# Expert items multiplied in fp32, the last two item groups moved among the first MLP products, and the weight loads reordered

### What does this kernel compute?

```python
x = x + experts(layernorm(x))
x = x + mlp(layernorm(x))

def experts(h):                       # ctx: 4 matrices W[e] of 256 x 256, used three times
    e = minimum(clip(tok, 0, 12499) // 3125, 3)
    g = silu(h @ W[e].T); u = h @ W[e].T
    return (g * u) @ W[e].T           # so z = h @ W.T once, y = (silu(z) * z) @ W.T
def mlp(h):                           # Wg, Wu: 2048 x 256, Wd: 256 x 2048
    inter = gelu_tanh(h @ Wg.T) * (h @ Wu.T)
    return inter @ Wd.T
```

### What does the change do?

The items' products become single fp32 matmuls: the expert matrices, the transposed item inputs and the transposed gated values are copied by ScalarE as fp32 and no longer split, so the low parts of VectorE for them are gone. The addresses of experts and tiles are computed once per engine. The order of the items' steps is written out anew: the last group's second half (`transpose_a(5)`, `item_out(5)`, its residual) stands among the products of the first MLP pair. The decoding of the first codes stands earlier on VectorE and GpSimd. The codes are loaded in three parts (pair 0; pairs 1 to 3; pairs 4 to 7), the scales right behind the first two, and the down codes ahead of the third part.

```diff
-        cT_hi = sb("cT_hi", [P, KT, EF], f32r)
-        cT_lo = sb("cT_lo", [P, KT, EF], f32r)
+        cT = sb("cT", [P, KT, EF], fp32)
+        item_hT = sb("item_hT", [P, 2, KT, 2 * P], fp32)
+        item_aT = sb("item_aT", [P, 2, KT, 2 * P], fp32)
...
+        def expert_cols(engine, code):
+            return [engine.snap(expert_of(code, i) * D) for i in range(ITEMS)]
+
+        def tile_of_item(engine, code):
+            return [engine.snap(tile_of(code, i)) if i else 0 for i in range(ITEMS)]
...
+            load_codes(0, 0, EARLY)
+            load_scales(0, 0, EARLY)
+            load_codes(1, EARLY, NPAIR // 2)
+            load_scales(1, EARLY, NPAIR)
             sp.dma_start(d_sc[:, :, :], down_s.rearrange("(h p) b -> p h b", p=P)).then_inc(s_dsc, 16)
             for j in range(TT):
                 sp.wait_ge(s_x[j], 16)
-            load_codes(1)
             sp.wait_ge(src_ps, 1)
             sp.dma_start(d_pk[:, :].rearrange("p (h c) -> p h c", h=KT),
                          down_w.rearrange("(h p) c -> p h c", p=P)).then_inc(s_dpk, 16)
+            load_codes(2, NPAIR // 2, NPAIR)
...
             gather(7)
+            shift_gu_scales(0, 0, EARLY)
+            dequant_gu(0)
             inv_std(3)
             inv_std(4)
...
             def item_in(s):
-                pe.wait_ge(ih_lo_ok, s + 1)
+                pe.wait_ge(ih_ok, s + 1)
                 if s >= 2:
                     pe.wait_ge(a_ready, s - 1)
                 for i in items(s):
                     c = pos(i)
-                    rows = slice(item_slot(s) + c * P, item_slot(s) + (c + 1) * P)
-                    cols = ds(expert_of(code, i) * D, D)
-                    mm = products(ps_z[s % 2][:, c * D:(c + 1) * D],
-                                  [(hT_hi[:, kt, rows], hT_lo[:, kt, rows],
-                                    cT_hi[:, kt, cols], cT_lo[:, kt, cols]) for kt in range(KT)])
+                    for kt in range(KT):
+                        mm = nc.tensor.matmul(ps_z[s % 2][:, c * D:(c + 1) * D],
+                                              item_hT[:, s % 2, kt, c * P:(c + 1) * P], cT[:, kt, ds(expert[i], D)],
+                                              start=kt == 0, stop=kt == KT - 1, skip_group_check=True)
                 mm.then_inc(z_ready, 1)
...
             def gate_up(n):
...
+                    if n == 0:
+                        pe.wait_ge(a_ready, GROUPS - 1 + m)
+                    if n == 0 and m == 1:
+                        transpose_a(GROUPS - 1)
+                    if n == 1:
+                        pe.wait_ge(a_ok if m else ih_ok, GROUPS)
...
-            for s in range(GROUPS + 2):
-                if s < GROUPS:
-                    item_in(s)
-                if s + 1 < GROUPS:
-                    transpose_item_h(s + 1)
-                if s == GROUPS + 1:
-                    transpose_h(0, (ps_h, ps_w), range(2, 4))
-                if s >= 2:
-                    item_out(s - 2)
-                if 1 <= s <= GROUPS:
-                    transpose_a(s - 1)
...
+            item_in(0)
+            transpose_item_h(1)
+            transpose_a(0)
+            item_in(1)
+            item_out(0)
+            transpose_item_h(2)
+            transpose_gu(0, 0, 0)
+            transpose_a(1)
+            item_in(2)
+            item_out(1)
...
+            item_in(4)
+            pe.wait_ge(w_lo_ok, 2)
+            transpose_h(0, (ps_h, ps_w), range(0, 2))
+            item_in(5)
+            transpose_a(4)
+            item_out(4)
+            transpose_h(0, (ps_h, ps_w), range(2, 4))
             pe.wait_ge(h_lo_ok, KT)
-            pe.wait_ge(a_ready, GROUPS)
-            pe.wait_ge(a_lo_ok, GROUPS)
             for t in range(NPAIR):
                 gate_up(2 * t)
+                if t == 0:
+                    item_out(GROUPS - 1)
...
-            for half in range(2):
-                for kt in range(KT):
-                    lo_c(half, kt)
+            dve.wait_ge(code_ok, 1)
+            code = dve.value_load(item_code[0:1, 0:1], min_val=0, max_val=E ** ITEMS - 1)
+            tile = tile_of_item(nc.vector, code)
+            plan_masks()
             ln_stats(0)
-            code = dve.value_load(item_code[0:1, 0:1], min_val=0, max_val=E ** ITEMS - 1)
-            plan_masks()
             ln_shift(0)
             ln_stats(1)
-            lo_item_h(0)
+            dve.wait_ge(s_gupk[0], 32)
+            decode_gu(0)
             ln_shift(1)
-            for s in range(GROUPS + 1):
-                if s >= 2:
-                    lo_item_a(s - 2)
...
+            gated(2)
+            residual1(1)
+            ln_shift(4)
+            lo_gu(0, 1, 1, ps_h)
+            dve.wait_ge(s_gupk[1], 32)
+            decode_gu(1)
+            gated(3)
+            residual1(2)
+            dve.wait_ge(x1_ready, items_through(2))
+            ln_stats(5)
+            dve.wait_ge(s_dpk, 16)
+            decode_d(0)
...
-            residual1(GROUPS - 1)
-            dve.wait_ge(s_dpk, 16)
-            decode_d(0)
-            dve.wait_ge(s_gupk[1], 32)
...
-            def chunk0_pair(t, early, last=False):
-                if early:
+            def chunk0_pair(t, early, last=False, first=False):
+                if early and not first:
                     decode_gu(t + EARLY)
+                if first:
+                    dve.wait_ge(a_ps, GROUPS)
                 multiply(2 * t, 0)
...
+                if first:
+                    residual1(GROUPS - 1)
                 multiply(2 * t + 1, 1)
```

More of the change, by code:

```diff
@@ L224, in _, with load_codes, load_scales @@
                 sp.dma_start(ctx_blocks[:, blocks, :], ctx_v[:, blocks, :]).then_inc(s_ctx[half], 16)
-            def load_codes(part):
-                pairs = slice(part * NPAIR // 2, (part + 1) * NPAIR // 2)
-                cols = slice(part * N // 2, (part + 1) * N // 2)
+            def load_codes(part, first, end):
                 for m, w in enumerate((gate_w, up_w)):
-                    sp.dma_start(gu_pk[:, m, cols].rearrange("p (g c) -> p g c", g=NPAIR // 2),
-                                 w.rearrange("(g p i) c -> p g (i c)", p=P, i=2)[:, pairs, :]
+                    sp.dma_start(gu_pk[:, m, first * 2 * P:end * 2 * P].rearrange("p (g c) -> p g c", c=2 * P),
+                                 w.rearrange("(g p i) c -> p g (i c)", p=P, i=2)[:, first:end, :]
                                  ).then_inc(s_gupk[part], 16)
[L234 to L237, removed]
+            def load_scales(part, first, end):
+                for m, s in enumerate((gate_s, up_s)):
+                    sp.dma_start(gu_sc[:, m, first:end, :].rearrange("p g (i b) -> p g i b", i=2),
+                                 s.rearrange("(g p i) b -> p g i b", p=P, i=2)[:, first:end, :, :]
+                                 ).then_inc(s_gusc[part], 16)
+            load_codes(0, 0, EARLY)
+            load_scales(0, 0, EARLY)
+            load_codes(1, EARLY, NPAIR // 2)
+            load_scales(1, EARLY, NPAIR)
             sp.dma_start(d_sc[:, :, :], down_s.rearrange("(h p) b -> p h b", p=P)).then_inc(s_dsc, 16)
@@ L327, in _, with shift_scales, shift_gu_scales @@
             pool.wait_ge(src_ok, 1)
+            def shift_scales(sc):
+                nc.gpsimd.tensor_scalar(sc, sc, FP4_SHIFT, 1.0, ALU.mult, ALU.mult).then_inc(scales_ok, 1)
+            def shift_gu_scales(part, first, end):
+                pool.wait_ge(s_gusc[part], 32)
+                for m in range(2):
+                    shift_scales(gu_sc[:, m, first:end, :].rearrange("p g b -> p (g b)"))
+                pool.wait_ge(scales_ok, 5 if part else 2)
             gather(0)
@@ L338, in _ @@
             gather(7)
+            shift_gu_scales(0, 0, EARLY)
+            dequant_gu(0)
             inv_std(3)
             inv_std(4)
[L341 to L344, removed]
+            inv_std(5)
             pool.wait_ge(s_dsc, 16)
[L346 to L351, removed]
+            shift_scales(d_sc[:, :, :].rearrange("p h b -> p (h b)"))
+            pool.wait_ge(scales_ok, 3)
+            dequant_d(0)
             inv_std(6)
-            dequant_d(0)
+            shift_gu_scales(1, EARLY, NPAIR)
+            dequant_gu(1)
             for t in range(NPAIR):
-                if t < LATE:
+                if 0 < t < LATE:
                     dequant_gu(t + EARLY)
@@ L434, in transpose_a @@
                 if s:
[L435 removed]
+                    pe.wait_ge(a_ok, s)
                 for f in range(KT):
@@ L442, in item_out @@
             def item_out(s):
-                pe.wait_ge(a_lo_ok, s + 1)
+                pe.wait_ge(a_ok, s + 1)
                 if s >= 2:
@@ L449, in item_out @@
                     c = pos(i)
[L450 to L454, removed]
+                    for f in range(KT):
+                        mm = nc.tensor.matmul(ps_y[s % 2][:, c * D:(c + 1) * D],
+                                              item_aT[:, s % 2, f, c * P:(c + 1) * P], cT[:, f, ds(expert[i], D)],
```

(161 more changed lines are left out.)

47 lines of the change are left out of this document (11 added, 36 removed).

### What did one profiled run look like?

One profiled execution on the slowest core, in us unless ns is written; L12 is line 12 of the kernel. 1 busy time (PEld: TensorE's weight loads), 2 busy tenths in 40 slices (PEclk: granted clock), 3 DMA queues, 4 the chain that ended last, 5 costly groups with the idle time before them and its releaser, 6 DMA issues.

```text
span 217.6 us, 3227 instructions
## 1 busy us (share of the span) xinstructions
PE 183.2 (84%) x1087; PEld 159.7 (73%) x1087; DVE 118.0 (54%) x257; ACT 79.1 (36%) x138; POOL 91.7 (42%) x113
## 2 busy tenths in 40 slices
PE   4715788654868999999999999999999999999950
PEld 1604677644747888888888988888988888888850
DVE  3666357655589999998988883331211211121150
ACT  2415366162524445454343443422323233232310
POOL 6657120311027665764647463245462233224234
PEclk9999999998899999999999999999999999999995
DMA  5932570000000000000000000000100000000002
GB/s 172 271 68 82 169 245 0 2 3 0 0 2 0 3 0 0 0 3 0 0 0 3 0 0 0 3 0 26 51 24 0 0 0 3 0 0 0 3 26 72
DMA packets 6719, 6.69 MB, mean 31 GB/s; under 512 B 2864, under 2 KB 5936, under 8 KB 6704
## 3 DMA queue, kind: packets, MB, share of 16 engines
q1 hardware_dynamic: 5936, 4.40, 6.7%
q0 software_dynamic: 768, 2.10, 3.3%
HBM read 5.44 MB, written 1.05 MB: 30 GB/s over the span
## 4 chain that ended last, share of the span: by engine, by line
PE 68%; DVE 18%; issue 4%; DMA 2%; DVEq 2%; POOL 2%; ACT 2%; POOLq 1%
PE bank L379 44%; PE bank L502 18%; DVE code_lh L869 3%; DVE x_sb L854 2%; DMA x_sb<-in_x,src 2%; PE bank L474 2%; DVE code_hi L867 2%; DVE wgu_lo L749 2%; POOL out_x L295 1%; DVEq L854 1%; PE bank L485 1%; DVE prod_lo L749 1%; DVE stats L813 1%; DVE prod L952 1%; DVE hT_lo L749 1%
## 5 line engine op out<-in xcount | busy, mean ns | idle before, releaser
L319 POOL TENSOR_TENSOR prod_lo<-prod,prod_hi 128x512 fp32r<-128x512 f32 x31 | 40.4, 1302 | 52.0 <-ACT prod_hi L597 52.0
L379 PE MATMUL bank<-hT_hi,wgu_hi 128*128 128x512 f32 x128 | 51.2, 400 | 1.4 <-DVE wgu_lo L749 1.4
L952 DVE TENSOR_TENSOR prod<-act_sb,bank 128x512 f32<-128x512 f32 x31 | 21.2, 685 | 54.9 <-PE bank L379 54.8
L379 PE MATMUL bank<-hT_hi,wgu_lo 128*128 128x512 f32 x128 | 50.6, 395 | 0.0
L379 PE MATMUL bank<-hT_lo,wgu_hi 128*128 128x512 f32 x128 | 50.5, 394 | 0.0
L657 ACT ACTIVATE act_sb<-bank 128x512 f32<-128x512 f32 x32 | 19.1, 597 | 40.9 <-PE bank L379 40.9
L502 PE MATMUL bank<-wd_hi,prod_hi 128*128 128x256 f32 x128 | 33.0, 291 | 0.0
L502 PE MATMUL bank<-wd_lo,prod_hi 128*128 128x256 f32 x128 | 31.8, 280 | 0.0
L597 ACT ACTIVATE prod_hi<-prod 128x512 fp32r<-128x512 f32 (+1 forms) x33 | 20.3, 618 | 30.2 <-DVE prod L952 28.8
L379 PEld LDWEIGHTS bank<-hT_hi,wgu_hi 128*128 128x128 f32 x128 | 24.1, 188 | 6.1 <-DVE wgu_lo L749 1.8
L379 PEld LDWEIGHTS bank<-hT_hi,wgu_lo 128*128 128x128 f32 x128 | 24.1, 188 | 5.8
(11 more groups left out here) (110 smaller groups left out, 274.2 us busy)
## 6 DMA issues: line engine op xcount, KB each, us to landing
ctx_sb<-in_ctx SPq DMA_DIRECT2D x2, 512.0 KB, 4.4
gu_pk<-in_L_ffn_gate_W_packed SPq DMA_DIRECT2D x2, 512.0 KB, 5.4
gu_pk<-in_L_ffn_up_W_packed SPq DMA_DIRECT2D x2, 512.0 KB, 6.5
d_pk<-in_L_ffn_down_W_packed SPq DMA_DIRECT2D x1, 1024.0 KB, 7.7
x_sb<-in_x,src POOLq DMA_INDIRECT x8, 3.5
out_x<-x_sb,src POOLq DMA_INDIRECT x8, 2.7
gu_sc<-in_L_ffn_gate_scales SPq DMA_DIRECT2D x1, 64.0 KB, 7.2
gu_sc<-in_L_ffn_up_scales SPq DMA_DIRECT2D x1, 64.0 KB, 7.8
```

The source lines that it names most:

```text
L319: nc.gpsimd.tensor_tensor(prod_lo[:, 1 - u, :], prod_sb[1 - u][:, :], prod_hi[:, 1 - u, :].bitcast(fp32), ALU.subtract).then_inc(i_lo_ok, 1)
L379: mm = nc.tensor.matmul(psum, w, m, start=first and n == 0, stop=last and n == 3 * len(terms) - 1, skip_group_check=True)
L952: tt(prod_sb[1 - u][:, :], act_sb[:, u, :], ps_up[u][:, :], ALU.mult).then_inc(inter_ready, 1)
```

### What were the times without the change?

| | before |
|---|---|
| median of 3 runs | 220.61 us (219.87 to 221.24) |
| the profiled execution: time | 219.37 us |
| the profiled execution: span in the trace | 217.6 us |
| TensorE matmuls busy | 183.2 us (84%) |
| VectorE busy | 118.0 us (54%) |
| ScalarE busy | 79.1 us (36%) |
| GpSimd busy | 91.7 us (42%) |

### Did it help?

New time over old: 0.968, so faster.

| | before | after |
|---|---|---|
| median | 220.69 us (219.87 to 221.24, 4 runs) | 213.61 us (213.27 to 214.14, 4 runs) |
| the profiled execution: time | 219.37 us | 214.14 us |
| the profiled execution: span | 217.6 us | 212.4 us |

The ratio after to before is 0.968 (95% interval 0.965 to 0.972): 7.1 us faster. In a second comparison, beside the last experiment, the changed kernel took 213.97 us against 220.32, a ratio of 0.971 (0.965 to 0.976). The heading speaks of the last two item groups among the first MLP products. In the kernel it is the second half of the last group alone: `item_out(4)` still stands ahead of the MLP.

The account below looks back on a forecast made before the run. The prediction took the items from 17.25 to 57.52 us as bound by waits between engines, not TensorE. An MLP start 10 us sooner plus 0.5 in the first pair takes 220.6 to about 210 us, range 204.5 to 216.5.

Parts of the forecast that it names:

- this cause: Item stage: output products stand behind VectorE low parts, two of up to 0.69 us per group, which the change removes.
- The gain of the item groups: Item stage: a group falls from 5.6 to about 4.9 us, 3.5 us over five groups.
- The price of an fp32 product: Item products: four fp32 matmuls cost 1.7 to 3.4 us per group and half, estimate 2.3, against 1.71 for twelve passes.
- The start of the MLP: End of item stage: the first MLP product starts near 47.5 us instead of 57.52.
- The earlier start: First item product: starts 1 to 1.5 us sooner, without its low part and with masks planned earlier.
- Moving the last group: Last group's second half among MLP products: hides its latency of some 5 us; the moved output product takes 2.5 us.
- Decoding early: First MLP pair, 13.6 us against 9.9 later because decoding starts there: decoding earlier gives back 3 us.
- address waits: Item stage: the change takes these waits off the chain between engines; no separate size given.
- The way to the other side: Item products: fp32 at twice three passes adds 19 us against 11 gained, near 228 us; chance of slower 0.06.

Follow-up runs that it names:

- the last experiment: Changed kernel with the last group's residual on VectorE right behind the first pair's first multiply, ahead of low part and decoding: 209.30 us, 0.952 of the kernel before.

### Why was the prediction right in its number and wrong in several of its terms?

**The main cause: VectorE's low parts were what the items waited for.** The kernel before with nothing changed but the items' products, fp32 in place of three passes, took 212.8 us, a ratio of 0.963 (0.955 to 0.971), where the whole change took 213.6. The changed kernel with the three passes and their low parts put back took 222.0 us, 1.0% more than the kernel before. The forecast of 210 us (range 204.5 to 216.5) named this cause; the time is 7.1 us down where it said 10.6. That the sum came this near is in part luck. It took too little for the fp32 products and too much for the moved group, and it left out a wait that cost some 4 us. In the profiled executions the span went from 217.6 to 211.0 us with the fp32 products alone, to 208.0 with the rest of the change but the last group left ahead of the MLP, and back to 212.4 with that group moved.

**The gain of the item groups was sized too small.** The forecast took one group of 5.6 us as typical and expected 4.9, 0.7 us a group, 3.5 us over five. A group of the changed kernel in which TensorE never waited long took 5.1 us. With the fp32 products alone, the stretch from the first item product to the MLP fell from 41.8 to 35.9 us, by 5.9. The typical group hid the long waits: TensorE waited 4.6 us before the fifth group's output product, whose low part stood behind two residuals, statistics and two low parts of weights, and at 52.06 us its passes then ran at the low clock. The sum had to be taken over all waits of the stage that end on `prod_lo` and `hT_lo`, not from one period.

**The price of an fp32 product was near.** The forecast had bounds of 1.7 and 3.4 us for two items, and an estimate of 2.3. It came out at 1.99 us behind a wait, where twelve passes took 1.71, and at 1.74 us where it follows another product, where twelve passes of the kernel before took 1.53:

```profile
33.42 1.53 PE bank L379 x12
```

So dropping the split cost TensorE 0.2 to 0.3 us for two items, a sixth more, in a stage in which TensorE had stood still for 13.3 us. Each fp32 product shows as two matmuls, 0.22 us apart at full clock, where a three-pass product shows as three of 0.12 us. By the Trainium skill, "FP8 and Floating Point Precision", section "TensorE Precision Notes", true fp32 makes four passes through the array. The trace agrees in time, if each of the two matmuls stands for two passes: 0.22 us is about two times 256 columns at 2.4 GHz (2 x 0.107).

**The start of the MLP was misread.** The forecast took 57.52 us as the first MLP product. That row was the last `item_out`, which uses the same helper line; the MLP started at 59.06. Against 57.52 the forecast of 47.5 was 10 us sooner; measured were 49.69 us, which is 9.4 us sooner than 59.06. The same misreading made the first pair 13.6 us long; it was 12.0. The tile names of a row (`cT_hi,prod` or `hT_hi,wgu`) tell the two apart, the line does not.

**The earlier start was not passed on.** The forecast counted 1 to 1.5 us for an earlier first item product. It came 2.3 us sooner in the changed kernel (14.98 against 17.25). But with the last group left ahead of the MLP, where the first item product stood at 14.82 us, the MLP started at 52.28, and with the fp32 products alone, where it stood at 16.60, at 52.50. What took these 1.6 us in between is open.

**Moving the last group brought nothing and cost 4 us.** The forecast said that it hides some 5 us and costs 2.5. With the group put back ahead of the MLP the kernel took 209.5 us, a ratio of 0.950 (0.942 to 0.958); with the group left where the change has it, but its residual ahead of the decoding in VectorE's queue, 209.3 us against 214.0 for the changed kernel on the same chip. The step that failed was to count the moved work on TensorE alone. The first down product waits for the residual of that group, and TensorE stood still for 2.6 us until VectorE had reached it, since it stood behind a low part that itself waited 2.0 us for TensorE and ScalarE, and behind 2.2 us of decoding. The products behind that wait lost another 1.5 us at the low clock. Moved well, the group costs nothing and gains nothing (209.3 and 209.5).

**Decoding early brings nearly what was said, but not in this kernel.** The forecast gave it 3 us. With the decoding put back, the changed kernel took 214.6 us against 213.6 and 214.0, a microsecond at most: the first pair ended with the wait for the moved group's residual in both. With the last group left ahead of the MLP, the first pair of the kernel with early decoding took 9.4 us, against 12.0 with the fp32 products alone and the decoding inside the pair. These 2.6 us are near the 3; the two kernels also differ in order, loads and addresses, so the part of the decoding rests on the chain of waits, which in the longer pair runs through it. What it is worth once the residual stands first was not tried.

**The addresses computed once brought nothing that the rows show.** The forecast took "address waits" off the chain. Between the two residuals of a group VectorE stood still for 0.52 us before, and for 0.52 or 0.53 us after; between those of the last group of the changed kernel, which the first down product waits for, it was 0.91, and why is open. This part alone was not run.

**The way to the other side did not come about.** It needed an fp32 product at twice the price of three passes; it costs 1.14 to 1.16 times (1.74 against 1.53 us, 1.99 against 1.71).

### What carries over to other kernels?

Where a product waits for an operand that is split into high and low parts, and TensorE has idle time in that stage, try the plain fp32 product: here it cost TensorE 0.2 to 0.3 us more for two items, and saved a VectorE step of up to 0.69 us per operand together with its place in the queue. When work of one stage is moved in among another's, list what its last instruction releases and give it a place in each engine's queue by that, ahead of any work that nobody waits for yet; here two residuals that stood two steps too late cost some 4 of the 11.0 us that the kernel gains with them in the right place. Such a wait can also hide what another part of the change is worth: the early decoding seemed to bring a microsecond at most with the wait there, and the pair was 2.6 us shorter without it. Read the start of a stage by the tiles of its first instruction where a helper line serves several stages.

### What did the runs show of the hardware that I had not expected?

TensorE's granted clock fell to its lower level (1.2 GHz of 2.4) in stretches of the first two MLP pairs that cost up to 1.6 us each. In the changed kernel it is 0.66 of full speed on average from 50 to 55 us and 0.69 from 65 to 70; the twelve-pass products of the MLP, 0.23 us a pass otherwise, are then 0.43 us apart, which is 512 columns at 1.2 GHz. Stretches of 5 us of the changed kernel and of the one with the residual first (PE busy, granted clock, DMA share, GB/s):

```profile
50.00:55.00 5.00, 5.00 (x18) 0.66 0.01 3
...
60.00:65.00 5.00, 2.43 (x19) 0.97 0.01 2
65.00:70.00 5.00, 5.00 (x20) 0.69 0.00 0
```

```profile
50.00:55.00 5.00, 4.70 (x23) 1.00 0.02 3
...
60.00:65.00 5.00, 4.99 (x31) 1.00 0.00 0
65.00:70.00 5.00, 5.00 (x34) 1.00 0.00 0
```

The fall at 65 us came behind the wait of 2.57 us for the residual: the down product after it began at full clock, and the products were slow from 64.7 us on, 1.5 us after the wait had ended. It showed in both profiled executions of the changed kernel. After a wait of 3.81 us at the same place, with the decoding late, the products were slow from the first one on, and after one of 2.19 us, with the three passes put back, from 0.7 us behind it. It did not show where that wait was gone. The kernel before has the same behind its wait of 4.63 us ahead of the fifth group's output product: twelve passes in 2.81 us instead of 1.71, in this stretch:

```profile
50.00:55.00 5.00, 2.94 (x14) 0.72 0.00 0
```

No such fall followed a wait of 1.98 us in the first pair of the kernel before. In the changed kernel the wait was thus paid for about one and a half times: 2.57 us of standing still, and some 1.5 us of slow products behind it. The fall at 51 us is less regular: both profiled executions of the changed kernel have it, the one with the decoding late and the one with the residual first do not, though TensorE runs the same instructions up to there and waits the same 1.90 us ahead of the MLP in all four. What sets it is left open.
